# One exponential per two heads and one maximum per head in an attention and expert kernel

### Which function is being tuned?

```python
def attention(x, ...):                       # x: (8, 512, 128), float32
    x_h = x.reshape(b, t, h, d).transpose(0, 2, 1, 3)
    xw = einsum('bhtd,hde->bhte', x_h, w_att_val)
    att = softmax(einsum('bhte,bhse->bhts', xw, x_h) / sqrt(d), axis=-1)
    vx = (x @ wv_w.T + wv_b).reshape(b, t, h, d).transpose(0, 2, 1, 3)
    o = einsum('bhts,bhsd->bhtd', att, vx).transpose(0, 2, 1, 3).reshape(b, t, e)
    return o @ out_w.T + out_b

x = x + attention(layernorm(x), ...)
# experts: relu router, top 2 of 8, softmax over the two, 512 places per expert,
# two-layer relu expert, weighted sum of the two expert outputs
x = x + experts(layernorm(x), ...)
```

### Which lines change?

A pair of banks now belongs to a ScalarE turn: `score` writes the two heads of a slot into the two banks of a pair (0 and 1, or 2 and 3), the semaphore is raised once after the second, and one ACTIVATE of 128x1024 takes the exponentials of both. A small product read by ScalarE takes one whole turn and uses the first bank of its pair. The weighted values collect in bank 4. VectorE's turns go over three single banks, 5 to 7: each head's `plain` product raises its own semaphore count, and each has a TENSOR_REDUCE of 128x512 of its own; a small product read by VectorE takes one single bank. In the parts left out, `dve_banks(...)[:, 0, :]` becomes `dve_bank(...)` in the readers of small products.

```diff
 SLOTS = 8
 UNITS = HG * TT
 PAIRS = HG * TT // 2
-ACT_BANKS, BANK_ACC, BANK_PAIRS = 3, 3, 4
+BANK_ACC, DVE_BANKS = 4, 3
 
 
 
...
     for G in range(FIRST, LAST):
         for j in range(SLOTS):
             if live(G, NG):
-                for i in range(2):
-                    act["exp", G, 2 * j + i] = len(act)
+                act["exp", G, j] = len(act)
             X, u = plain_of(G, j)
             if live(X, NG):
-                dve["plain", X, u] = len(dve)
+                for i in range(2):
+                    dve["plain", X, 2 * u + i] = len(dve)
             for name, reader, i, part in small_uses(G, j):
                 mine = act if reader == "act" else dve
                 mine[name, i, part] = len(mine)
...
         ps = ctx.enter_context(nc.psum_tensor("ps", [P, 8, 512], F32))
         acc = ps[:, BANK_ACC, :]
 
-        def act_bank(name, i, part=0):
-            return ps[:, ACT_TURN[name, i, part] % ACT_BANKS, :]
-
-        def dve_banks(name, i, part=0):
-            first = BANK_PAIRS + 2 * (DVE_TURN[name, i, part] % 2)
+        def act_banks(name, i, part=0):
+            first = 2 * (ACT_TURN[name, i, part] % 2)
             return ps[:, first:first + 2, :]
+
+        def dve_bank(name, i, part=0):
+            return ps[:, BANK_ACC + 1 + DVE_TURN[name, i, part] % DVE_BANKS, :]
 
 
         att_in, raw_in, loaded, small_in = sem("att_in"), sem("raw_in"), sem("loaded"), sem("small_in")
...
 
             def keys(X):
                 sp.wait_ge(split_k_done, X + 1)
-                need(sp, act_full, act_turn("exp", X - 4, UNITS - 1))
+                need(sp, act_full, act_turn("exp", X - 4, SLOTS - 1))
                 sp.dma_start_transpose(stacked(ks[X % 4]), flat(ka[X % 2])).then_inc(kT_in[X % 4], 16)
 
             def queries(X):
                 sp.wait_ge(split_done, X + 1)
-                need(sp, dve_full, dve_turn("plain", X - 2, PAIRS - 1))
+                need(sp, dve_full, dve_turn("plain", X - 2, UNITS - 1))
                 sp.dma_start_transpose(stacked(qs[X % 2]), flat(qa[X % 4])).then_inc(qT_in[X % 2], 16)
 
             def queries_less_maxima(X):
                 sp.wait_ge(m_done, X + 1)
-                need(sp, act_full, act_turn("exp", X - 2, UNITS - 1))
+                need(sp, act_full, act_turn("exp", X - 2, SLOTS - 1))
                 sp.dma_start_transpose(stacked(qm[X % 2]), flat(qa[X % 4])).then_inc(mT_in[X % 2], 16)
 
             def blanks(n):
...
                 st, pair = j // 2, j % 2
                 if j == 0 and i == 0:
                     pe.wait_ge(*landed(mT_in, G))
-                need(pe, act_read, act_turn("exp", G, 2 * j + i) - ACT_BANKS)
+                if i == 0:
+                    need(pe, act_read, act_turn("exp", G, j) - 2)
                 head = slice(STACK * i, STACK * i + STACK)
-                pe.matmul(act_bank("exp", G, 2 * j + i), ks[G % 4][head, pair, st * P:(st + 1) * P],
-                          qm[G % 2][head, pair, :], start=True, stop=True).then_inc(act_full, 1)
+                mm = pe.matmul(act_banks("exp", G, j)[:, i, :], ks[G % 4][head, pair, st * P:(st + 1) * P],
+                               qm[G % 2][head, pair, :], start=True, stop=True)
+                if i == 1:
+                    mm.then_inc(act_full, 1)
 
             def plain(X, u, i):
 
...
                 if u == 0 and i == 0:
                     pe.wait_ge(*landed(kT_in, X))
                     pe.wait_ge(*landed(qT_in, X))
-                if i == 0:
-                    need(pe, dve_read, dve_turn("plain", X, u) - 2)
+                need(pe, dve_read, dve_turn("plain", X, 2 * u + i) - DVE_BANKS)
                 head = slice(STACK * i, STACK * i + STACK)
-                mm = pe.matmul(dve_banks("plain", X, u)[:, i, :], qs[X % 2][head, pair, tt * P:(tt + 1) * P],
-                               ks[X % 4][head, pair, :], start=True, stop=True)
-                if i == 1:
-                    mm.then_inc(dve_full, 1)
+                pe.matmul(dve_bank("plain", X, 2 * u + i), qs[X % 2][head, pair, tt * P:(tt + 1) * P],
+                          ks[X % 4][head, pair, :], start=True, stop=True).then_inc(dve_full, 1)
 
             def values(G, st):
 
                 if st == 0:
                     need(pe, av_out, G)
                     pe.wait_ge(act_read, act_turn("qv", G // GB, 1))
-                pe.wait_ge(act_read, act_turn("exp", G, HG * st + HG - 1))
+                pe.wait_ge(act_read, act_turn("exp", G, 2 * st + 1))
                 for h in range(HG):
                     mm = pe.matmul(acc[32 * h:32 * h + D + 1, :], va[G // GB % 3][:, st, HG * (G % GB) + h, :],
                                    probs[:, st, h, :], start=(st == 0), stop=(st == TT - 1))
...
 
             def small(name, reader, i, part):
                 if reader == "act":
-                    need(pe, act_read, act_turn(name, i, part) - ACT_BANKS)
-                    bank = act_bank(name, i, part)
+                    need(pe, act_read, act_turn(name, i, part) - 2)
+                    bank = act_banks(name, i, part)[:, 0, :]
                 else:
-                    need(pe, dve_read, dve_turn(name, i, part) - 2)
-                    bank = dve_banks(name, i, part)[:, 0, :]
+                    need(pe, dve_read, dve_turn(name, i, part) - DVE_BANKS)
+                    bank = dve_bank(name, i, part)
                 if name == "avT":
                     pe.wait_ge(av_out, i + 1)
                     mm = token_transposes(bank, lambda tt: av[:, tt * P:(tt + 1) * P])
...
             def exps(G, j):
                 st, pair = j // 2, j % 2
                 need(act, av_part, TT * (G - 1) + st + 1)
-                for i in range(2):
-                    act.wait_ge(act_full, act_turn("exp", G, 2 * j + i))
-                    act.activation(probs[:, st, 2 * pair + i, :], act_bank("exp", G, 2 * j + i),
-                                   ACT.Exp, scale=SCALE).then_inc(act_read, 1)
+                act.wait_ge(act_full, act_turn("exp", G, j))
+                act.activation(probs[:, st, 2 * pair:2 * pair + 2, :], act_banks("exp", G, j),
+                               ACT.Exp, scale=SCALE).then_inc(act_read, 1)
 
             def read_out(name, i, part):
-                src = act_bank(name, i, part)
+                src = act_banks(name, i, part)[:, 0, :]
                 func, bias = ACT.Copy, 0.0
                 if name == "oT":
                     dst = oT[:, :]
...
                 pair, tt = u // TT, u % TT
                 if u == 0:
                     need(v, m_done, X - 1)
-                v.wait_ge(dve_full, dve_turn("plain", X, u))
-                v.tensor_reduce(neg_max[X % 2][:, pair, tt, :, 0], dve_banks("plain", X, u), AXIS.X,
-                                ALU.max, negate=True).then_inc(dve_read, 1)
+                for i in range(2):
+                    v.wait_ge(dve_full, dve_turn("plain", X, 2 * u + i))
+                    v.tensor_reduce(neg_max[X % 2][:, pair, tt, i, :], dve_bank("plain", X, 2 * u + i), AXIS.X,
+                                    ALU.max, negate=True).then_inc(dve_read, 1)
 
             def side_work(G, j):
 
...
 
                 m, into = neg_max[X % 2], qa[X % 4]
                 pool.wait_ge(*landed(qT_in, X))
-                pool.wait_ge(dve_read, dve_turn("plain", X, PAIRS - 1))
+                pool.wait_ge(dve_read, dve_turn("plain", X, UNITS - 1))
                 pool.tensor_scalar(into[:, :, :, :, MROW:MROW + 1], m[:, :, :, :, :], 1.0, 0.0, ALU.mult, ALU.add)                    .then_inc(max_q, 1)
                 pool.wait_ge(max_q, X + 1)
                 pool.tensor_tensor(into[:, :, :, :, MROW + 1:MROW + 2], m[:, :, :, :, :],
```

More of the change, by code:

```diff
@@ L693, in read_heads @@
                 b, g = G // GB, G % GB
-                t4 = dve_banks("avT", G)[:, 0, :].rearrange("p (t h c) -> p t h c", t=TT, h=HG)
+                t4 = dve_bank("avT", G).rearrange("p (t h c) -> p t h c", t=TT, h=HG)
                 need(v, dve_read, dve_turn("avT", G - 1))
@@ L706, in read_out @@
                 v.wait_ge(dve_full, dve_turn("out", b))
-                v.tensor_tensor(x2_all[:, b, :, :].rearrange("p t c -> p (t c)"), dve_banks("out", b)[:, 0, :],
+                v.tensor_tensor(x2_all[:, b, :, :].rearrange("p t c -> p (t c)"), dve_bank("out", b),
                                 x_bo[:, :, :].rearrange("p t c -> p (t c)"), ALU.add).then_inc(dve_read, 1)
@@ L751, in route @@
                     v.tensor_tensor(logits[:, :, :],
-                                    dve_banks("logit", i)[:, 0, 0:TT * NE].rearrange("p (t e) -> p t e", t=TT),
+                                    dve_bank("logit", i)[:, 0:TT * NE].rearrange("p (t e) -> p t e", t=TT),
                                     rb2_row[:, :].rearrange("p (a e) -> p a e", a=1).broadcast_to([P, TT, NE]),
@@ L797, in route @@
                     v.wait_ge(dve_full, dve_turn("rank", i))
```

(4 more changed lines are left out.)

### What does the profiler show before the change?

The page is one execution under the profiler, slowest core; times in us unless marked ns, Lnnn a source line. Parts: engine busy times, 40 slices in busy tenths (PEclk is TensorE's granted clock), DMA queues, the critical chain, the costliest instruction groups (busy, mean ns, idle before and its releaser), DMA issues.

```text
span 592.5 us, 9429 instructions
## 1 busy us (share of the span) xinstructions
PE 499.1 (84%) x3015; PEld 176.4 (30%) x3015; DVE 417.8 (71%) x794; ACT 347.4 (59%) x676; POOL 307.3 (52%) x648
## 2 busy tenths in 40 slices
PE   4389999999999999999999999999997513999800
PEld 2032223222323322332322233222323201777600
DVE  3898888879988996898799889979922230344425
ACT  2047787878787777777787877787785201222100
POOL 5964442753377458528853864683360642255520
PEclk9679999999999999999999999999999565999965
DMA  6356645464446526342342364143210001244138
GB/s 192 55 96 136 108 108 108 81 134 90 89 108 117 121 58 104 77 55 45 73 72 39 56 91 69 24 91 56 19 23 1 2 3 56 82 136 140 36 135 312
DMA packets 127784, 50.36 MB, mean 85 GB/s; under 512 B 105833, under 2 KB 119873, under 8 KB 127736
## 3 DMA queue, kind: packets, MB, share of 16 engines
q1 hardware_dynamic: 122936, 44.82, 36.4%
q0 software_dynamic: 3072, 2.52, 1.6%
q10 hardware_dynamic: 1728, 2.43, 1.2%
HBM read 13.64 MB, written 14.78 MB: 48 GB/s over the span
## 4 chain that ended last, share of the span: by engine, by line
PE 69%; DVE 13%; DMA 5%; issue 4%; ACT 4%; POOL 2%; SPq 2%; POOLq 0%; DVEq 0%; ACTq 0%
PE ps L425 18%; PE ps L401 14%; PE ps L413 10%; DVE neg_max L832 7%; PE ps L469 5%; PE ps L530 5%; PE ps L520 5%; PE ps L431 4%; ACT probs L581 3%; PE ps L459 3%; DMA probs<-expert_rows 2%; PE ps L464 2%; PE ps L478 1%; PE ps L473 1%; DMA x_all<-in_L_attn_x_dram 1%
## 5 line engine op out<-in xcount | busy, mean ns | idle before, releaser
L832 DVE TENSOR_REDUCE neg_max<-ps 128x2 f32<-128x1024 f32 x256 | 308.3, 1219 | 36.3 <-PE ps L413 34.7
L581 ACT ACTIVATE probs<-ps 128x512 f32<-128x512 f32 x512 | 273.4, 605 | 79.5 <-PE ps L401 79.4
L401 PE MATMUL ps<-qm,ks 64*128 64x512 bf16 x512 | 136.9, 386 | 7.9 <-ACT probs L581 5.5
L413 PE MATMUL ps<-ks,qs 64*128 64x512 bf16 x512 | 133.9, 386 | 10.1 <-DVE neg_max L832 9.8
L425 PE MATMUL ps<-probs,va 128*9 128x512 f32 x1024 | 133.9, 595 | 0.1
L1071 POOL DMA_INDIRECT dispatched_rows<-rec,slot x64 | 64.0, 1001 | 35.5 <-issue 28.1
L401 PEld LDWEIGHTS ps<-qm,ks 64*128 64x128 bf16 x512 | 35.8, 93 | 150.6 <-ACT probs L581 115.1
L1025 POOL TENSOR_SCALAR qa<-neg_max 128x16 bf16<-128x16 f32 x32 | 8.4, 261 | 101.8 <-DVE neg_max L832 101.8
L1112 POOL DMA_INDIRECT expert_rows<-y,meta x32 | 31.1, 971 | 45.6 <-DVE y L899 38.3
L413 PEld LDWEIGHTS ps<-ks,qs 64*128 64x128 bf16 x512 | 34.1, 95 | 37.7 <-DVE neg_max L832 23.1
L469 PE MATMUL ps<-yT,rw_s 128*128 128x512 f32 x64 | 37.0, 669 | 0.8 <-ACT yT L612 0.8
(11 more groups left out here) (132 smaller groups left out, 549.1 us busy)
## 6 DMA issues: line engine op xcount, KB each, us to landing
expert_rows<-blank SPq DMA_DIRECT2D x16, 256.0 KB, 3.0
w<-in_L_ffn_ew_dram SPq DMA_DIRECT2D x16, 256.0 KB, 2.7
probs<-expert_rows SPq DMA_DIRECT2D x8, 512.0 KB, 7.4
dispatched_rows<-blank SPq DMA_DIRECT2D x4, 520.0 KB, 3.1
rec_l<-dispatched_rows SPq DMA_DIRECT2D x8, 260.0 KB, 3.9
x_all<-in_L_attn_x_dram SPq DMA_DIRECT2D x8, 256.0 KB, 5.3
out_dram<-probs ACTq DMA_DIRECT2D x8, 256.0 KB, 4.5
dispatched_rows<-rec,slot POOLq DMA_INDIRECT x64
```

What stands on the lines that cost most here:

```text
L401: pe.matmul(act_bank("exp", G, 2 * j + i), ks[G % 4][head, pair, st * P:(st + 1) * P], qm[G % 2][head, pair, :], start=True, stop=True).th ...
L413: mm = pe.matmul(dve_banks("plain", X, u)[:, i, :], qs[X % 2][head, pair, tt * P:(tt + 1) * P], ks[X % 4][head, pair, :], start=True, stop ...
L581: act.activation(probs[:, st, 2 * pair + i, :], act_bank("exp", G, 2 * j + i), ACT.Exp, scale=SCALE).then_inc(act_read, 1)
L832: v.tensor_reduce(neg_max[X % 2][:, pair, tt, :, 0], dve_banks("plain", X, u), AXIS.X, ALU.max, negate=True).then_inc(dve_read, 1)
```

### How long did it take before?

| | before |
|---|---|
| median of the timed runs | 593.53 us |
| the profiled execution's own time | 594.22 us |
| span of its trace | 592.5 us |
| TensorE matmul busy | 499.1 us (84%) |
| VectorE busy | 417.8 us (71%) |
| ScalarE busy | 347.4 us (59%) |
| GpSimd busy | 307.3 us (52%) |
| chain that ended last | PE 69%, DVE 13%, DMA 5%, issue 4%, ACT 4%, POOL 2% |

### What was predicted before the run?

It took TensorE as busiest but coupled to ScalarE and VectorE by the banks, with VectorE short of spare time. From 593.5 us, 11 us of exposed VectorE time less 6 us of ScalarE waits gave 598.5 us, range 584 to 613 us.

### What happened to the run time?

Slower: a run takes 2.5% more time than it did.

The kernel after the change takes 609.13 us (median, 608.08 to 610.40 us) where the kernel before took 594.35 us over the runs on that chip: a ratio of 1.0252, with a 95% interval of 1.0228 to 1.0276. The kernel is 14.8 us slower. The profiled execution has a span of 607.9 us, against 592.5 us before.

What follows compares the result with a forecast made beforehand.

Steps and rivals of the forecast that it cites:

- VectorE has much less spare time than ScalarE: In the 256 attention slots, banks couple the engines; of 100 us VectorE is busy 86.76, ScalarE 76.18.
- ScalarE saves 0.1 to 0.2 us a slot: Attention slots: one merged exponential saves an instruction's fixed part, 0.1 to 0.2 us a slot.
- The estimate of 1.03 us for the doubled exponential: ScalarE in the slots: an exponential over both heads takes about 1.03 us, where one of 512 columns takes 604 ns.
- Fewer waits for ScalarE give back about 6 us: Score matmuls in the slots: released sooner by ScalarE, they take about 6 us off the total.
- the exponential after both heads: ScalarE in the slots: an exponential begins only after both heads; a counter-effect given no size.
- the small product in one of two turns: ScalarE's banks: a small product takes one of two turns instead of one of three; a counter-effect given no size.
- a score starts sooner because its turn looks back two slots: Score matmuls in the slots: some start sooner as a turn now looks back two slots; no separate size.
- VectorE pays the fixed part twice, of which 11 us are exposed: VectorE's split reduce: 0.05 to 0.16 us more a slot, 13 to 41 us in all; 40% of 27 us exposed.
- its way to the other side: Rival: waits for ScalarE truly limit, VectorE's added time stays in idle time, first maximum starts earlier; 584 us; faster 0.27.
- the missing bank: VectorE's banks: three single banks buffer one and a half slots, two pairs buffered two; TensorE meets late maxima more often; unsized.

### Why the kernel got slower, and where the prediction failed

**The main cause.** What makes the kernel slower is how ScalarE uses its four banks after the change, in two pairs with one exponential over each, and not VectorE's second reduce. With VectorE's side in full (one maximum per head over three single banks) and ScalarE with one exponential per head over four single banks, the kernel took 591.35 us, 0.9969 of the kernel before; the change, which differs from that only in ScalarE's turns over pairs of banks and its merged exponential, took 1.0252. The difference of 2.8% is some 17 us. A run with the turns in pairs but an exponential per head took 600.09 us (1.0108), so that the coarser turns cost 8.7 us and the merging some 8.5 us more.

**How it costs that.** A slot computes the scores of two heads, and TensorE may write a pair of banks again once ScalarE has read the turn two before. Where a small product for ScalarE stands between two slots, it uses up one of two turns, and the next score has to wait for the whole exponential of the slot ahead of it. With four single banks such a slot, the seventh of a group, took 1.12 us from score to score, with pairs 1.62 us (the next slot then gave back 0.32 us on average). The merged exponential then makes this loop longer still, 1.81 us, because it starts 0.73 us after the score products instead of 0.48 us. It waits for the count of the second head, behind a product for the maxima that stands between the two in TensorE's queue. With the two scores put next to each other in the queue, it started after 0.49 us, the loop fell to 1.57 us, and the kernel took 597.37 us. The same reordering also brought the kernel before from 594.19 to 587.55 us, but nearly all of that in other slots: there the product for the maxima waited for VectorE and held up the second score, which no longer happens once VectorE's reduce is split. How many of the 8.5 us are the late start is thus read from the slots and not from the totals. The Trainium skill says on its page "TensorE: Matmul & The Clock Gate", in "The mechanism", that matmuls start and end strictly in their program order. By that rule the second score can't finish ahead of the product in front of it, and the exponential's late start agrees with it. The recorded starts don't: they have the second score 0.01 us behind the first and the product between them 0.22 us behind it.

**"VectorE has much less spare time than ScalarE", so its added time decides.** True as a reading of busy time (86.76 against 76.18 us of 100), wrong as a reason. What an engine adds to the time here depends on which product waits for it, and not on its busy share. ScalarE was idle for 73.5 us waiting for scores from 60 to 440 us, and after the change, with less work, for 93.9 us. The Trainium skill says on its page "Perfetto Trace Analysis", in "Optimizing Scalar/DVE Operations", that grouping into larger operations can help an engine that is saturated, and that where ScalarE or VectorE isn't saturated but holds others up, breaking up instructions may get work done sooner. The runs agree for both engines: merging ScalarE's exponentials cost 8.5 us, and splitting VectorE's reduces, with its four banks kept, gained 2.5 us.

**"ScalarE saves 0.1 to 0.2 us a slot."** The estimate of 1.03 us for the doubled exponential was right (1023 ns), and two separate ones span 1.08 us when back to back, so the gain is 0.06 us, under the range. It bought nothing, since the later start is 0.25 us.

**"Fewer waits for ScalarE give back about 6 us."** This term failed. It had the wrong sign, and against it stand some 17 us. Both mechanisms, the exponential after both heads and the small product in one of two turns, were named in the prediction and entered the sum with no size. The forecast that a score starts sooner because its turn looks back two slots is borne out by no slot. The first two slots of the second group did get shorter (1.81 and 1.82 us before, 1.63 and 1.65 us after), but they are just as short with VectorE's side of the change alone and ScalarE as before, so that gain is VectorE's. In slots with a small product for ScalarE the turn looks back one slot only.

**"VectorE pays the fixed part twice, of which 11 us are exposed."** The added duration was at the low end of the forecast 0.05 to 0.16 us a slot: two reduces span 1.28 us against 1.22 us for one, and VectorE's busy time in the slots rose by 12.4 us where the sum took 27 us. But the split alone, with four single banks, gained 2.5 us (590.96 us, 0.9953), and VectorE waited 22.2 us for its products instead of 34.7 us, as the first reduce can start after one product. The prediction had named this as its way to the other side. What costs is the bank: with three banks instead of four, 601.18 us. So VectorE's side alone cost 7.7 us beside three single banks of ScalarE, near the 11 us forecast, but as a price of the missing bank, which the prediction named and did not size by itself. The bank that VectorE gave up is worth as much at ScalarE: moved there as a fourth single bank, it brought the time down from 601.18 to 591.35 us. In the change it is bound up in the second pair instead.

**The direction and the range.** Slower was forecast and came. The rise was put at 5 us and was 14.8 us: the measured time lay inside the range of 584 to 613 us, but the sum was carried by VectorE and had ScalarE's side as a gain. What VectorE's three banks cost beside ScalarE's pairs was not run, and the 2.8% is the price of ScalarE's side with three VectorE banks.

### What carries over to other kernels?

Before merging two instructions of an engine that has idle time, write down the loop that its buffers form: when the merged one can start, when it releases, and how many turns stand between. Count the small users in that ring too, since one small product in a ring of two turns made score and exponential take their turns one after the other here. And look at what stands in the producer's queue ahead of the last part that the merged instruction waits for.

### What did the runs show of the hardware?

- The count of a product comes in the order of TensorE's queue: with a product of another purpose between two score products, the instruction waiting for the second started 0.73 us after the first, with the two adjacent 0.49 us, though the records put both starts within 0.01 us in both cases. So the recorded start of such a product didn't tell when it was done.
- Two back-to-back exponentials of 128x512 from PSUM span 1.08 us and one of 128x1024 takes 1.02 us; two reduces of 128x512 span 1.28 us and one of 128x1024 takes 1.22 us. Twice the duration of a single instruction (604 and 683 ns) overstates the pair.
- The order of four independent products in each slot is worth 1.05% of the kernel before (587.55 against 594.19 us), with no other edit. A product that waits for its bank also holds up the product behind it, though that one's bank is free: the second score started 0.19 and 0.31 us late in two slots of each batch, and on time with the scores first.
